# One of four one-hots of each sorting group made on ScalarE, and the clearing of a key buffer put in other steps

## What was changed

For the groups that are made within passes 0 and 1 (24 groups), DVE makes three one-hots instead of four. ScalarE makes the fourth with two activations of 128x512: the square of the difference of column number and rank, into a new buffer, and then the larger of 0 and 1 minus this square, into the group's buffer. They stand ahead of the other extra work of the step. The users of a group wait for both engines. The 16 groups of the first sort, made before pass 0, stay with DVE. The eight clears of the second key buffer, before one in each of the steps 12 to 19 of pass 0, now stand two each in steps 22, 24, 26 and 28.

```diff
--- before.py
+++ after.py
@@ -174,6 +174,8 @@
         wconvT = [atT[0:64, l, 0:128] for l in range(2)]
         val = sb("val", [CONTRACT, SLOTS, BH * 64], F32)
         stage = sb("stage", [128, 2, 512], F32)
+        apart = sb("apart", [128, N], BF16)
+        one_col = sb("one_col", [128, 1], F32)
         chunk_words = sb("chunk_words", [128, 192], F32)
@@ -266,7 +268,7 @@
             "dve_link act_link pool_link "
-            "f0_ready f1_ready f2_ready fT_psum fT_hi fT_lo onehot perm_out0 perm_out1 perm_out2 perm_out3 perm_out4 perm_out5 perm_out6 perm_out7 "
+            "f0_ready f1_ready f2_ready fT_psum fT_hi fT_lo onehot last_apart last_onehot perm_out0 perm_out1 perm_out2 perm_out3 perm_out4 perm_out5 perm_out6 perm_out7 "
             "perm_in0 perm_in1 perm_in2 perm_in3 perm_in4 perm_in5 perm_in6 perm_in7 sorted_psum sorted_sb sorted_low heads_in key_hi key_lo "
             "cen_done z_psum z_ready unit_psum unit_sb unit_dve unit_out0 unit_out1 unit_out2 unit_out3 first_out0 first_out1 first_out2 first_out3 first_out4 value_in0 value_in1 value_in2 value_in3 "
@@ -372,6 +374,19 @@
         def stored(v):
             return 16 * sum(w % 4 == v % 4 for w in range(UNITS[0], v))
+        def slot_free(eng, n):
+            if n >= 8:
+                eng.wait_ge(S["sorted_psum"], n - 7)
+            if 16 <= n < 40:
+                eng.wait_ge(S[f"perm_out{n % 8}"], 16 * ((n - 8) // 8))
+        def group_made(eng, n):
+            eng.wait_ge(S["onehot"], n + 1)
+            if n >= NT * BH:
+                eng.wait_ge(S["last_onehot"], n + 1 - NT * BH)
         def all_stored(eng, q):
@@ -513,7 +528,7 @@
             def perm_out(j):
                 n = 8 + j
-                sp.wait_ge(S["onehot"], n + 1)
+                group_made(sp, n)
                 sp.dma_start(perm_dram[j], perm[:, n % 8, :, :].rearrange("p m r -> p (m r)"))\
                     .then_inc(S[f"perm_out{n % 8}"], 16)
@@ -913,6 +928,20 @@
                 behind(exponentials, p, t - 1, 1 - k)
                 behind(factors, p, t - 3, 1 - k)
+            def last_one_hot(q, j):
+                n, m, u = NT * BH * q + j, M - 1, PASSES[q][0]
+                r = (m * B + BH * u + j // NT) * NT + j % NT
+                act.wait_ge(S["ranked"], 1)
+                if n > NT * BH:
+                    act.wait_ge(S["last_onehot"], n - NT * BH)
+                nc.scalar.activation(apart[:, :], iota[:, :], ACT.Square, bias=ranks[:, r:r + 1], scale=-1.0)\
+                    .then_inc(S["last_apart"], 1)
+                slot_free(act, n)
+                act.wait_ge(S["last_apart"], n + 1 - NT * BH)
+                nc.scalar.activation(perm[:, n % 8, m, :], apart[:, :], ACT.Relu, bias=one_col[:, 0:1], scale=-1.0)\
+                    .then_inc(S["last_onehot"], 1)
             def harden(a):
                 act.wait_ge(S["alpha_ready"], a + 1)
@@ -924,11 +953,15 @@
             for p in range(len(PASSES)):
                 first = {ROOT_AT: [lambda p=p: root(PASSES[p - 1][1] + 1)]} if p else {
-                    12 + i: [lambda i=i: clear_keys(1, i)] for i in range(8)}
+                    22 + i // 2 * 2: [lambda i=i: clear_keys(1, i), lambda i=i: clear_keys(1, i + 1)] for i in range(0, 8, 2)}
                 if p == len(PASSES) - 1:
                     for a in range(3):
                         first[9 + 2 * a] = [lambda a=a: harden(a)]
-                pipeline(act, p, step, 3, spare_work(p, first, prepare, after))
+                plan = spare_work(p, first, prepare, after)
+                if p < 2:
+                    for j in range(NT * BH if p == 0 else 8):
+                        plan[6 + j] = [lambda j=j: last_one_hot(p + 1, j)] + plan.get(6 + j, [])
+                pipeline(act, p, step, 3, plan)
             root(2)
             for j in range(AFTER):
                 after(1, j)
@@ -949,7 +982,7 @@
                     n = NT * (BH * q + b) + nt
                     if n < MADE:
-                        pe.wait_ge(S["onehot"], n + 1)
+                        group_made(pe, n)
                     else:
                         pe.wait_ge(S[f"perm_in{n % 8}"], 16 * ((n - MADE) // 8 + 1))
                     if b >= 2 and nt == 0:
@@ -1256,6 +1289,7 @@
                 v.memset(wcen[l][:, :], 0.0)
                 link(v.memset(wdif[l][:, :], 0.0))
             v.memset(zero_col[:, :], 0.0)
+            v.memset(one_col[:, :], 1.0)
             link(v.memset(eps_col[:, :], EPS))
             variances = [0]
@@ -1439,11 +1473,8 @@
                 u, l = PASSES[q]
                 b, nt = j // NT, j % NT
                 n = NT * BH * q + j
-                if n >= 8:
-                    dve.wait_ge(S["sorted_psum"], n - 7)
-                if 16 <= n < 40:
-                    dve.wait_ge(S[f"perm_out{n % 8}"], 16 * ((n - 8) // 8))
-                for m in range(M):
+                slot_free(dve, n)
+                for m in range(M if q == 0 else M - 1):
                     r = (m * B + BH * u + b) * NT + nt
                     ins = v.tensor_scalar(perm[:, n % 8, m, :], iota[:, :], ranks[:, r:r + 1], None, ALU.is_equal)
                 ins.then_inc(S["onehot"], 1)
```

## The computation

```python
inds_sorted = _sorted_indices(coords.transpose(0, 2, 1))      # 4 orders (Morton, Hilbert) of the 512 points
inds_list = [_window_inds(s) for s in inds_sorted]            # 10 neighbours of each point in each order
f0 = feats.transpose(0, 2, 1)
g1 = _get_graph_features(f0, inds_list, perm1, W_lin1, b_lin1)   # gather, then softmax attention in each window
h1 = jnp.einsum('oc,bnkc->bonk', W_conv1, g1)
feats1 = _lrelu(_instance_norm(h1, (2, 3))).max(axis=-1)
g2 = _get_graph_features(feats1.transpose(0, 2, 1), inds_list, perm2, W_lin2, b_lin2)
...
```

## Where the time went without the edit

| what | value |
|---|---|
| median of 3 runs | 619.36 us (617.85 to 620.5) |
| profiled execution | 621.78 us, span 620.0 us |
| TensorE (matmuls) busy | 494.1 us, 80% |
| DVE busy | 476.5 us, 77% |
| ScalarE (ACT) busy | 346.5 us, 56% |
| GpSimd (POOL) busy | 381.0 us, 61% |
| one-hots, L1448 on DVE | 160 instructions, 54.4 us, mean 405 ns |
| exponentials, L902 on ScalarE | 172 instructions, mean 451 ns |
| factors out of PSUM, L910 on ScalarE | 172 instructions, mean 555 ns |
| sorted features out, L765, L767, L773 on ScalarE | 16 each, mean 584, 196 and 632 ns |
| key clears, L891 on ScalarE | 8 instructions, mean 1072 ns |

### One profiled run, no edit

One profiled execution on the slowest core, in us unless ns is written; L12 is line 12 of the kernel. 1 busy time (PEld: TensorE's weight loads), 2 busy tenths in 40 slices (PEclk: granted clock), 3 DMA queues, 4 the chain that ended last, 5 costly groups with the idle time before them and its releaser, 6 DMA issues.

```text
span 620.0 us, 15641 instructions
## 1 busy us (share of the span) xinstructions
PE 494.1 (80%) x5295; PEld 319.6 (52%) x5300; DVE 476.5 (77%) x1533; ACT 346.5 (56%) x741; POOL 381.0 (61%) x460
## 2 busy tenths in 40 slices
PE   1767773749778978799996889999797868888957
PEld 1723331236434745455574556668564545665736
DVE  6887599948998765997864787887489678778861
ACT  7449995744575643646664464556354552654251
POOL 9540596036656877658875866777486977766100
PEclk9979997878999986999998999999797987988988
DMA  3200540255755342049155486726426411111000
GB/s 79 41 18 8 156 123 17 56 165 226 252 212 204 96 84 47 27 113 279 56 134 104 120 253 209 232 72 172 105 60 199 141 41 30 50 42 39 13 0 35
DMA packets 53918, 66.82 MB, mean 108 GB/s; under 512 B 8798, under 2 KB 41482, under 8 KB 53816
## 3 DMA queue, kind: packets, MB, share of 16 engines
q1 hardware_dynamic: 42340, 57.85, 32.3%
q10 hardware_dynamic: 10464, 7.77, 4.0%
q0 software_dynamic: 1040, 0.25, 0.4%
HBM read 36.84 MB, written 21.38 MB: 94 GB/s over the span
## 4 chain that ended last, share of the span: by engine, by line
POOL 43%; issue 21%; DVE 16%; PE 12%; SPq 3%; DMA 2%; ACT 2%; POOLq 0%; DVEq 0%
POOL xq L685 23%; POOL at L703 18%; DVE arena L1427 4%; DVE arena L1448 2%; PE bank L1195 2%; SPq L417 2%; PE bank L1175 2%; PE bank L1209 1%; PE bank L1030 1%; PE bank L1021 1%; PE bank L1167 1%; PE bank L1037 1%; POOL arena L720 1%; DMA arena<-split_scratch 1%; POOL arena L657 1%
## 5 line engine op out<-in xcount | busy, mean ns | idle before, releaser
L703 POOL TENSOR_TENSOR at<-ex,rs 120x336 f32<-120x336 f32 x172 | 130.1, 756 | 126.7 <-DVE rs L1570 125.7
L685 POOL TENSOR_TENSOR xq<-arena 128x480 f16<-128x480 f32 x172 | 178.0, 1035 | 26.9 <-ACT arena L773 21.1
L902 ACT ACTIVATE ex<-bank 120x336 f32<-120x336 f32 x172 | 77.6, 451 | 183.8 <-PE bank L1183 127.8
L1559 DVE TENSOR_REDUCE mx<-bank 120x16 bf16<-120x336 f32 x172 | 85.4, 496 | 92.7 <-PE bank L1175 91.6
L1195 PE MATMUL bank<-ident,at 120*84 120x120 f32 x688 | 109.8, 285 | 23.7 <-POOL at L703 22.9
L1209 PE MATMUL bank<-atT,val 106*32 106x120 f32 (+1 forms) x1376 | 96.4, 293 | 18.0 <-issue 8.5
L910 ACT COPY atT<-bank 84x480 f32<-84x480 f32 x172 | 95.4, 555 | 21.0 <-PE bank L1195 20.0
L1195 PEld LDWEIGHTS bank<-ident,at 120*84 120x84 f32 x688 | 73.7, 128 | 53.2 <-POOL at L703 46.7
L1175 PE MATMUL bank<-arena,xq 128*128 128x84 f16 x1376 | 90.6, 213 | 11.5 <-DMA arena<-arena 5.5
L1175 PEld LDWEIGHTS bank<-arena,xq 128*128 128x128 f16 x1376 | 78.3, 103 | 27.4 <-POOL xq L685 11.3
L1563 DVE TENSOR_REDUCE sm<-ex 120x16 f32<-120x336 f32 x172 | 84.5, 491 | 0.0
(11 more groups left out here) (204 smaller groups left out, 633.5 us busy)
## 6 DMA issues: line engine op xcount, KB each, us to landing
perm_scratch<-arena SPq DMA_DIRECT2D x24, 512.0 KB, 3.5
arena<-perm_scratch SPq DMA_DIRECT2D x24, 512.0 KB, 6.2
val<-value_scratch SPq DMA_DIRECT2D x86, 105.0 KB
val<-value_scratch SPq DMA_DIRECT2D x86, 52.5 KB
arena<-split_scratch SPq DMA_DIRECT2D x8, 512.0 KB, 5.2
arena<-arena SPq DMA_DIRECT2D x48, 66.0 KB
value_scratch<-stage ACTq DMA_DIRECT2D x10, 256.0 KB, 5.5
arena<-FX SPq DMA_DIRECT2D x32, 64.0 KB, 2.1
```

The costliest lines, as they stand in the source:

```text
L685: ins = g.tensor_tensor(out, src, cen, ALU.subtract)
L703: g.tensor_tensor(by_head(at[0:ROWS, k, :]), by_head(ex[0:ROWS, k, :]), spread(heads(rs[0:ROWS, k, :]), SPAN), ALU.mult).then_inc(S["a_rea ...
L902: nc.scalar.activation(ex[0:ROWS, k, :], bank[k][0:ROWS, 0:BH * COLS], ACT.Exp, scale=HEAD_SCALE)\
L1559: v.tensor_reduce(heads(mx[0:ROWS, k, :]), score_columns(k), AX.X, ALU.max).then_inc(S["mx_done"], 1)
```

## Measured

Change in run time: +2.0%.

The changed kernel takes 630.38 us (median of 4 runs, 629.81 to 632.43) against 618.78 us before (4 runs, 617.85 to 620.5). The ratio is 1.0204, with a 95% interval of 1.0173 to 1.0236; the quotient of the two medians, 1.019, lies in it. By the medians it is 11.6 us slower. The two profiled executions took 621.78 and 630.91 us, with spans of 620.0 and 629.1 us; so the traces have 9.1 us of the difference to show. The profiled execution of before lies 3.0 us above its median, the one of after 0.5 us.

The account below looks back on a forecast made before the run. The prediction took DVE to set the pace in the sorting steps: 7.2 us saved less 1.5 us gives 5.7 us won, less 3.5 us for the clears, 2.2 us faster, about 617.2 us, between 613 and 622 us.

Parts of the forecast that it names:

- DVE sets the pace in the sorting steps, and a one-hot less is worth 0.3 us a step: Sorting steps of passes 0 and 1: taking one one-hot per group from DVE saves 7.2 us over 16 and 8 steps.
- ScalarE's pair costs 1.25 us and fits a plain step: Sorting steps: ScalarE's two activations, about 0.62 us each, fit the about 1.85 us it has to spare.
- The steps with other extra work cost 1.5 us of the gain: Sorting steps that also copy sorted features or prepare centre features: ScalarE holds up the exponentials, leaving 5.7 us gain.
- The moved clears cost 3.5 us: Key clears behind the sorting steps: 8.6 us in all, about 3.9 us beyond ScalarE's pauses, 3.5 us charged to the path.
- The way to the slower side: ScalarE becomes the bound in sorting steps, only 2 us won there, bursts cost 5 us: 622.4 us; slower by over 0.5%: 0.15.

## Review

### Why the prediction was wrong

I forecast 617.2 us, in a range of 613 to 622; the kernel takes 630.38 us, 11.6 us above the 618.78 of before.

The main cause of the slowdown is where ScalarE's new and moved work stands in its order: an engine works in order, and TensorE's queue holds work of the step behind instructions that need ScalarE's results. Two runs show it, each with the same amount of work as the changed kernel. With the one-hot only put behind the other work of its step the kernel took 622.27 us. With the clears one to a step, and not in pairs, it took 625.93 us.

By the two profiled executions 7.8 of 9.1 us come from steps 22 to 30, with the pairs of key clears, and 4.7 us (1.0 in pass 0, 3.7 in pass 1) from the sorting steps, with a one-hot ahead of the step's other work; the rest of the kernel took 3.4 us less, which is within what it varies by from run to run. Against the forecast the order of the two is the other way round. The sorting steps were to win 5.7 us and lost 4.7, which is 10.4 us of the miss; the clears were to cost 3.5 us and cost 7.8, which is 4.3 us.

**DVE sets the pace in the sorting steps, and a one-hot less is worth 0.3 us a step.** Right for the plain steps: 2.92 us became 2.65. It was no sum over all 24 steps, though. With the fourth one-hot left out altogether, and nothing put in its place, the kernel took 613.7 us against 618.2, 4.5 us less and not 7.2. In the profiled execution 3.4 us came from pass 0, where the two steps that wait for sorted features won nothing, and none from pass 1, where TensorE was granted 1.2 of its 2.4 GHz for a while and was busy without a pause.

**ScalarE's pair costs 1.25 us and fits a plain step.** The size was off: 0.72 us each with 0.11 us between them, 1.55 us. The Trainium skill, in "ScalarE: Activation LUTs", section "What ACT_TABLE_LOAD costs", puts an activation whose bias is a column operand at about 280 + 0.833 N ns, which gives an estimate of 706 ns for 512 columns; this trace agrees with 722 ns. The cast that I took instead has no such operand and took 617 ns. It did fit the plain steps all the same, which were as short (2.65 us) as with no one-hot on ScalarE at all.

**The steps with other extra work cost 1.5 us of the gain.** This is the step that failed most. I weighed ScalarE's work against its spare time, and did not ask who waits for what stands behind the one-hot. In step 8 of pass 0 TensorE has in its queue, ahead of the transposes, a product that needs two casts of ScalarE. The first cast began 1.4 us later by the two timelines, TensorE waited 1.90 us instead of 0.45, then ran at a granted clock of 0.60, and the step took 5.84 us instead of 2.91. In pass 1 the sorting steps lost 3.7 us by such waits at the full clock. With the one-hot behind the casts, TensorE's wait was 0.46 us, the step took 3.24 us, and the sorting steps of pass 0 took 43.4 us: 4.2 us less than before, where the changed kernel took 1.0 us more. Of these 4.2 us about 1.1 come from the clears having left those steps, and the sorting steps of pass 1 still took 1.0 us more than before, so that even this order won only about 2 us (an estimate) of the 5.7.

**The moved clears cost 3.5 us.** The direction was right, the size not. I summed ScalarE's work over eight steps, set it against its pauses, and gave the bursts no price of their own. Moved alone, the clears added 5.1 us to steps 22 to 30 (24.2 against 19.1 us) and took 1.1 us from the sorting steps, where I had counted them as free; these 4 us are near to the forecast. The whole kernel then took 624.48 against 618.18 us. Together with the one-hots the same pairs added 7.8 us, with TensorE granted 0.81 of its clock in these steps instead of 0.93. One clear a step added 1.6 us to the same steps, at full clock. The work is the same, so what costs is the burst: 2.0 us of clears in one piece with 1.4 us of sorted features behind them in two of the steps. TensorE then waits 1.83 and 2.06 us for the exponential, and only 0.87 us at the longest when the clears come singly.

**The way to the slower side.** I had named ScalarE as a bound in the sorting steps and bursts of 5 us, for 622.4 us, and gave a slower kernel 15%. The two places were the right ones, but the prices far too low: 3 us slower in place of 11.6. That sum still had a gain in the sorting steps, where the changed kernel lost 4.7 us, since it left out TensorE's order and the fall of its clock.

Would the clears have been better left where they were? Not by the time of the kernel: with the one-hots moved and the clears in their old steps it took 630.9 us. Steps 12 to 21 of pass 0 then took 5.2 us more than in the changed kernel, since one-hot and clear (2.6 us) and the step's exponentials and copies (1.0 us) are more than the 2.65 us that the other engines need. Steps 22 to 30 took 7.8 us less. That the whole was no faster goes mostly with pass 1, whose sorting steps took 3.3 us more at a lower clock, though nothing in them was changed; why is open.

Left open: why the clock fell deeper in the changed kernel than with the clears moved alone. No run combined single clears, or clears in their old steps, with the one-hot behind, so whether ScalarE's one-hots can make the kernel faster at all is not shown.

### What to carry to other kernels

Before work goes to an engine that looks half idle, look at each step for what stands behind the new work in that engine's order, and at which engine has in its own queue something that waits for it: there the new work can cost its full length, and more if TensorE's granted clock falls (here 2.9 us in one step for 1.55 us of work). Put such work last in its step, and in pieces shorter than the slack between two results that others wait for; a sum of pauses over several steps says nothing of one burst.

### What the runs showed of the hardware

GpSimd's clears (128x1056 in fp32, 1.07 us from one to the next) held up DVE's one-hots (128x512 in fp16, 0.27 us from one to the next on their own): 9 one-hots in 8.56 us beside 8 clears, instead of 36 in 9.66 us. The Trainium skill, in "SBUF — State Buffer", section "Who interferes with whom", says that DVE in a two-port mode and GpSimd shut each other out of shared ports for a whole instruction; the count of about one one-hot to one clear agrees with that. In which mode these one-hots ran no run here shows. ScalarE's one-hots in fp16 and bf16 ran beside DVE's at an even 720 to 731 ns.

TensorE's clock fell to its lower level (1.2 of 2.4 GHz) around single waits of about 2 us on ScalarE: in the changed kernel the granted clock was 0.60 from 153.1 to 157.0 us after a wait of 1.90 us, with transposes of 1.01 instead of 0.57 us, and 0.52 from 211 to 218 us, around a wait of 2.06 us. It did not fall with each of them. In pass 1 of the same trace a wait of 1.90 us came with a granted clock of 1.00, and with the clears moved alone a wait of 1.84 us was followed by scores at 0.48 us, the full pace.
